# Attention set-up: token load and first norm ahead of the tables, first band between the stacks, first key shift on VectorE

## The chip, the cores and the metric

One core of one Trainium2 chip runs the whole program in one launch. The metric is the device time of the program in microseconds, the median of several runs.

## The reference

The program computes three stages over 8 sequences of 750 tokens of width 192, in float32:

```python
h = top_k_tokens(x)                                   # 525 of 750 tokens of each sequence, by a normed score
h = h + attention(layernorm(h), qkv_w, qkv_b, out_w, out_b, rel_pos_emb)
h = h + kan_layer(kan_layer(layernorm(h), w1), w2)    # spline layers

# attention: 12 heads of 16; rel_emb = rel_pos_emb[clip(s - t, -16, 16) + 16]
attn_scores = einsum('bhtd,bhsd->bhts', q, k)
rel_scores  = einsum('bhtd,tsd->bhts', q, rel_emb)
attn = softmax((attn_scores + rel_scores) * scale)
out  = einsum('bhts,bhsd->bhtd', attn, v) @ out_w.T + out_b
```

## The kernel before

The program has three blocks, one after the other, each with its own tiles and semaphores: `select_and_prepare` (ranks the tokens, writes the kept rows to `sorted_dram`, prepares the spline weights), `attention`, and `spline_layers`. A block begins on all engines when the one before it has ended. Only the beginning of `attention` is changed.

`attention` works batch by batch (b = 0 to 7). The order on each engine is written out by hand, and semaphores alone tie the engines. For a batch:

- `load_tokens` (SP) brings 525 rows into `ht`: four tiles of 128 rows and a tail of 13. `norm_stats` and `norm_moments` (VectorE), `norm_root` (GpSimd) and `norm_scale` (VectorE) give `xn`.
- Jobs on TensorE, each read back by ScalarE or VectorE: X turns `xn` into `xT`; QK j (0 to 7) makes the queries `qf` and keys `kf`, channels on 96 partitions; D i (0 to 4) multiplies the queries by the relative-position table `EB` (`ED` for the tail) into `DS`; V j makes the values; K j is the scores of 128 queries against the 13 tail keys, the first job that reads the stack.
- `shift_keys` (GpSimd) adds a column of the position table `ET` to the keys: low keys `kl`, then high keys in place in `kf`. Two instructions of 96 x 525 each.
- The queries Q, the low keys KLO and the high keys KHI are each split into three bf16 parts in `XP`: `split_a` (ScalarE), `split_b` (VectorE), `split_c` (ScalarE), `split_d` (GpSimd). `XP` has two slots, so KHI takes Q's slot: `split_a` of KHI waits until the parts of Q have been stored.
- `store_parts` writes the parts to `parts_dram` (one DMA each), and `load_stack` brings them back stacked into `QKS`, 6 DMAs of 98.4 KB for each of Q, KLO, KHI and each half c of the heads, 36 in all. The first half of the heads needs 18 of them.
- `spread` (GpSimd) lays `DS` out as rows in `U` (8 bands zb), `store_rows` writes a band to `skew_dram` and `load_band` reads it back skewed into `Z`. `Z` and `U` hold two bands, so band zb+2 waits until band zb has been scored.
- Then 51 steps in 11 groups: four groups of six heads of the first half, three tail groups, four groups of the second half. A step is `pe_score` (L778, L779, L783), `dve_max`, `act_exp`, `pe_turn`, a split and `pe_weigh`. Group g of the first four needs band g; the tail groups and all later ones need the second half of the stack.

In the loop, the preparation of batch b + 1 lies between the steps of batch b. Only for batch 0 does it stand alone, ahead of the first score, in this order: SP issues the weights (`wnat`, which lies in the bytes of `XP`), the biases, six loads of `ET` (transposed, 4-byte elements), then waits for two memsets and loads the tokens of batches 0 and 1, writes zeros into `skew_dram` (952 KB) and into the padding, stores the three parts, loads all 36 pieces of the stack, stores rows 0 and 1 and loads bands 0 and 1. GpSimd fills all tables first, scales the bias, makes `ED` and `EB`, and only then does the first `norm_root`. TensorE, ScalarE and VectorE wait at the start of the block for all tables (`tables` at 5) and all small loads (`setup_in` at 16 * 11).

`mhalf` and `nt_` are small tiles of `norm_root`; `zero` is a view of `U`; `Count.at(b, k)` is the semaphore's value once item k of batch b is done. 

Of the kernel before, what the change touches and what calls it, by code (L numbers as in the profile page):

```python
# [9 lines left out]
ALU = mybir.AluOpType  # L10
# [4 lines left out]
B, N, D = 8, 750, 192  # L15
T = int(N * 0.7)
H, HD = 12, 16
# [11 lines left out]
NT = -(-T // 128)  # L29
# [400 lines left out]
def attention(nc, sb, pb, sem, qkv_w, qkv_b, out_w, out_b, rel, sorted_dram, parts_dram, skew_dram, h2_dram,  # L430
# [130 lines left out]
    stack_in = [Count(sem(f"stack_in{i}"), 16 * 18) for i in range(2)]  # L561
    rows_out = Count(sem("rows_out2"), 16 * 4)
    setup_in = sem("setup_in")
    shifts_ready = sem("shifts_ready")
    zeros_ready = sem("zeros_ready")
    skew_ready = sem("skew_ready")
# [33 lines left out]
    def new_no(b, kind, j):  # L600

        return first_no(kind, j) if b == 0 else job_no(b - 1, kind, j)
# [534 lines left out]
    def load_tokens(sp, b):  # L1137
        rows = sorted_dram[bass.ds(b * N, T), :] if not isinstance(b, int) else sorted_dram[b * N:b * N + T, :]
        sp.dma_start(ht[:, b % 2, 0:NT - 1, :], rows[0:128 * (NT - 1), :].rearrange("(i p) d -> p i d", p=128))\
          .then_inc(ht_in[b % 2].sem, 16)  # L1140
        sp.dma_start(ht[0:TAIL, b % 2, NT - 1, :], rows[128 * (NT - 1):T, :]).then_inc(ht_in[b % 2].sem, 16)

    def store_parts(sp, b, s):
# [29 lines left out]
        nc.gpsimd.tensor_tensor(hres[:, :, :], ht[:, b % 2, :, :], bo[:, :].unsqueeze(1).broadcast_to([128, NT, D]),  # L1173
                                ALU.add).then_inc(hres_ready.sem, 1)

    def shift_keys(pool, b, high):

        if high:
            pool.wait_ge(keys_shifted.sem, keys_shifted.at(b, 1))
        else:  # L1180
            pool.wait_ge(job_free, new_no(b, "QK", 7) + 1)
        for c in range(2):
            nc.gpsimd.tensor_scalar((kf if high else kl)[:, c, :], kf[:, c, :],
                                    ET[:, R - 1:R] if high else ET[:, 0:1], None, ALU.add)\
              .then_inc(keys_shifted.sem, 1)

# [38 lines left out]
    with nc.Block() as block:  # L1225

        @block.sync
        def _(sp):
            sp.dma_start(wnat[:, 0:6, :], qkv_w.rearrange("(j p) d -> p j d", p=HALF)).then_inc(setup_in, 16)
            sp.dma_start(wnat[:, 6:8, :], out_w.rearrange("(j p) d -> p j d", p=HALF)).then_inc(setup_in, 16)  # L1230
            sp.dma_start(bqk[:, :], qkv_b[0:4 * HALF].rearrange("(j p) -> p j", p=HALF),
                         allow_slow_non_contiguous=True).then_inc(setup_in, 16)
            sp.dma_start(bv[:, :], qkv_b[2 * D:3 * D].partition_broadcast(128)).then_inc(setup_in, 16)
            sp.dma_start(bo[:, :], out_b.partition_broadcast(128)).then_inc(setup_in, 16)
            for h in range(NH2):
                sp.dma_start(ET[h * HD:(h + 1) * HD, :], rel.rearrange("r d -> d r"),
                             allow_slow_non_contiguous=True).then_inc(setup_in, 16)
            sp.sem_inc(ut_out.sem, 16)
            sp.sem_inc(zt_in.sem, 16)
            sp.wait_ge(zeros_ready, 2)  # L1240
            load_tokens(sp, 0)
            load_tokens(sp, 1)
            sp.dma_start(skew_dram[:, :, 0:127], zero.rearrange("p (i w) -> p i w", w=127)).then_inc(skew_ready, 16)
            for dram in (h2_dram, x2_dram):
                sp.dma_start(dram[T + TOK:T + TOKP, :], zero[0:TOKP - TOK, 0:D]).then_inc(skew_ready, 16)
            for s in range(3):
                store_parts(sp, 0, s)
            for c in range(2):
                for s in range(3):
                    load_stack(sp, 0, c, s)  # L1250
            for zb in range(2):
                store_rows(sp, 0, zb)
            for zb in range(2):
                load_band(sp, 0, zb)

            def turn(b, more):
                store_rows(sp, b, 2)
                load_band(sp, b, 2)
                store_rows(sp, b, 3)
                store_tail_rows(sp, b)  # L1260
                load_tail_band(sp, b)
# [12 lines left out]
                if more:  # L1274
                    store_parts(sp, b + 1, 0)
                    sp.wait_ge(scored.sem, scored.at(b, TSTEP))
                    load_stack(sp, b + 1, 0, Q)
                load_band(sp, b, 6)
                load_band(sp, b, 7)
                if more:  # L1280
                    store_parts(sp, b + 1, 1)
                    store_parts(sp, b + 1, 2)
                    load_stack(sp, b + 1, 0, KLO)
                    load_stack(sp, b + 1, 0, KHI)
                    store_rows(sp, b + 1, 0)
                    load_band(sp, b + 1, 0)
                    store_rows(sp, b + 1, 1)
                    load_band(sp, b + 1, 1)
                    for s in range(3):
                        load_stack(sp, b + 1, 1, s)  # L1290
                else:
                    store_results(sp, b)

            loop_batches(sp, turn)
            sp.wait_ge(rows_out.sem, rows_out.at(B - 1, 63))

        @block.gpsimd
        def _(pool):
            chain = Chain(pool, pool_chain)
            nc.gpsimd.memset(zero, 0.0).then_inc(zeros_ready, 1)  # L1300
            nc.gpsimd.memset(ht[:, :, :, :], 0.0).then_inc(zeros_ready, 1)
            nc.gpsimd.memset(V[:, NK, :], 0.0).then_inc(tables, 1)
            nc.gpsimd.memset(attn[:, :, :], 0.0).then_inc(tables, 1)
            nc.gpsimd.memset(hres[:, :, :], 0.0).then_inc(hres_ready.sem, 1)
            nc.gpsimd.memset(QM[:, :, :, :], 0.0).then_inc(tables, 1)
            nc.gpsimd.memset(Z[:, 2 * NH2:UT_, :], 0.0).then_inc(tables, 1)
            chain(nc.gpsimd.memset(QZ[:, :, :], 0.0))
            chain(nc.gpsimd.memset(mk[:, :, :], 0.0))
            chain(nc.gpsimd.memset(mhalf[:, :], -0.5))
            chain(nc.gpsimd.memset(hm[:, :], 1.0))  # L1310
            chain(nc.gpsimd.memset(blk[:, :], 1.0))
            chain(nc.gpsimd.memset(VS[:, 0:NK, :, 0:1], 1.0))
# [7 lines left out]
            for c in range(2):  # L1320
                chain(nc.gpsimd.tensor_copy(mk[:, c, c * NH2:(c + 1) * NH2], hm[:, :]))
                chain(nc.gpsimd.tensor_copy(VS[0:TROWS, NK, c * NH2:(c + 1) * NH2, 0:1], blk[:, :].unsqueeze(2)))
            pool.wait_ge(setup_in, 16 * 11)
            chain(nc.gpsimd.tensor_scalar(bqk[:, 0:2], bqk[:, 0:2], -SCALE, None, ALU.mult))
            nc.gpsimd.memset(nt_[:, :], 0.0).then_inc(tables, 1)

            chain(nc.gpsimd.tensor_scalar(ED[:, :], ET[:, :], ET[:, 0:1], None, ALU.subtract))
            for h in range(NH2):
                chain(nc.gpsimd.tensor_scalar(EB[:, h, :], ED[:, :], hm[:, h:h + 1], None, ALU.mult))
            pool.sem_inc(shifts_ready, 1)  # L1330
            pool.sem_inc(normed.sem, 2)
            norm_root(pool, chain, 0, 0)
            repeat_tail_tokens(pool, 0)
            mask_tail_queries(pool, 0)
            split_d(pool, 0, Q)
            shift_keys(pool, 0, 0)
            shift_keys(pool, 0, 1)
            split_d(pool, 0, KLO)
            split_d(pool, 0, KHI)
            pool.wait_ge(skew_ready, 48)  # L1340
            spread(pool, 0, 0)
            spread(pool, 0, 1)
            split_values(pool, chain, 0, 0)
            chain.rewind()

# [47 lines left out]
        @block.scalar  # L1393
        def _(act):
            act.sem_inc(exped.sem, 3)
            act.wait_ge(tables, 5)
            act.wait_ge(setup_in, 16 * 11)
            for j in range(JSETUP):
                read_job(act, "W", j, j, 0, True)
            for k, (kind, j) in enumerate(FIRST_JOBS):  # L1400
                if kind != "V":
                    read_job(act, kind, j, JSETUP + k, 0, True)
                if (kind, j) == ("QK", 5):
                    split_a(act, 0, Q)
# [35 lines left out]
        def _(pe):  # L1440
            pe.sem_inc(turned.sem, 24)
            pe.sem_inc(scored.sem, STEPS)
            pe.sem_inc(weighed.sem, 2)
            pe.wait_ge(setup_in, 16 * 11)
            pe.wait_ge(tables, 5)
            for j in range(JSETUP):
                pe_job(pe, "W", j, j, 0, True)
            for k, (kind, j) in enumerate(FIRST_JOBS):
                pe_job(pe, kind, j, JSETUP + k, 0, True)
            pe_job(pe, "K", 0, JBODY - 1, 0)  # L1450
            for n in range(3):
# [34 lines left out]
        def _(dve):  # L1486
            dve.sem_inc(lo_ready.sem, 2)
            dve.sem_inc(o_read.sem, 2)
            dve.wait_ge(tables, 5)
            dve.wait_ge(zeros_ready, 2)  # L1490
            dve.wait_ge(setup_in, 16 * 11)
            norm_stats(dve, 0, 0)
            norm_moments(dve, 0, 0)
            norm_scale(dve, 0, 0)
            split_b(dve, 0, Q)
            split_b(dve, 0, KLO)
            split_b(dve, 0, KHI)
            for j in range(3):
# [610 lines left out]
```

## Time and profile before

| | us |
|---|---|
| median of 3 runs | 2358.08 (2352.57 to 2360.18) |
| the profiled execution, its own time | 2353.8 |
| its span, first to last instruction | 2352.0 |
| attention block starts | 232.14 |
| first score of batch 0 | 318.44 |
| TensorE busy over the span | 1897.5 (81%) |
| VectorE busy over the span | 1941.6 (83%) |
| ScalarE, GpSimd busy over the span | 1550.8, 549.1 |

Times of the profile count from the start of the span. In the rows, PE is TensorE, PEld its weight loads, DVE VectorE, ACT ScalarE, POOL GpSimd, SPq the DMA issues of SyncE. Between a row's brackets stands how long the engine was idle before it and who ended that.

### The profile page before, as it was taken

How to read it: one execution, taken by the hardware profiler on the slowest of the kernel's cores; microseconds unless marked ns; L12 is line 12 of the kernel's file. 1: busy time of each engine (PE TensorE's matmuls, PEld its weight loads, DVE VectorE, ACT ScalarE, POOL GpSimd, SP SyncE). 2: the span in 40 equal slices, each digit the busy share in tenths (PEclk: the TensorE clock that was granted, in tenths of full speed). 3: DMA queues.
4: the chain of work that ended last, by engine and by line, in shares of the span. 5: the costliest groups of instructions: out<-in, count | busy, mean ns of one | idle time of the engine just before them, and what ended most of it. 6: DMA issues, size and time to landing. Idle time of an engine off the chain costs nothing. (4 is left out here: it accounts for less than half of the span.)

```text
span 2352.0 us, 43632 instructions
## 1 busy us (share of the span) xinstructions
PE 1897.5 (81%) x16810; PEld 1413.3 (60%) x16810; DVE 1941.6 (83%) x3242; ACT 1550.8 (66%) x2324; POOL 549.1 (23%) x822
## 2 busy tenths in 40 slices
PE   0311358888888888898857899999999999999978
PEld 0211247777777777777744466666666666666646
DVE  5954148888888888878845799999999999999997
ACT  4744237676667676767635677777777777777773
POOL 1333524353444444443310000010000210000001
PEclk9655679999999999999977999999999999999999
DMA  4444464656555655646312000000000000000000
GB/s 137 132 110 167 84 135 112 151 121 135 137 132 129 145 125 142 139 118 132 105 35 118 1 6 11 6 16 11 6 11 6 16 11 6 11 6 11 11 1 16
DMA packets 197328, 170.70 MB, mean 73 GB/s; under 512 B 23035, under 2 KB 192946, under 8 KB 195906
## 3 DMA queue, kind: packets, MB, share of 16 engines
q1 hardware_dynamic: 190989, 162.93, 28.8%
q0 software_dynamic: 4608, 4.66, 0.7%
q8 instruction: 134, 2.20, 0.4%
q14 instruction: 72, 0.59, 0.1%
q10 hardware_dynamic: 1525, 0.31, 0.1%
HBM read 98.26 MB, written 69.55 MB: 71 GB/s over the span
## 5 line engine op out<-in xcount | busy, mean ns | idle before, releaser
L1687 PE MATMUL L<-W2S,E 128*128 128x384 f16 x2112 | 523.6, 327 | 22.4 <-DVE low L1772 13.0
L1689 PE MATMUL L<-W2S,E 128*128 128x192 f16 x2112 | 518.9, 247 | 0.0
L1758 DVE TENSOR_TENSOR E<-E,SP 128x3072 f16<-128x3072 f16 x242 | 432.3, 1790 | 0.0
L1014 DVE SCALAR_TENSOR_TENSOR PTL<-TB,PTH 128x512 f16<-128x512 f32 (+1 forms) x496 | 299.0, 611 | 90.8 <-ACT PTH L1007 87.6
L1666 PE MATMUL L<-E,W1S 128*128 128x384 f16 x1056 | 346.3, 328 | 15.3 <-DVE E L1758 12.5
L989 ACT ACTIVATE P<-S,least 128x512 f32<-128x512 f32 x408 | 277.8, 681 | 115.5 <-DVE P L1038 111.4
L1007 ACT ACTIVATE PTH<-TB 128x512 f16<-128x512 f32 (+1 forms) x496 | 265.6, 535 | 133.8 <-PE TB L797 113.9
L1667 PE MATMUL L<-E,W1S 128*128 128x384 f16 x1056 | 346.2, 328 | 0.0
L1668 PE MATMUL L<-E,W1S 128*128 128x384 f16 x1056 | 346.1, 328 | 0.0
L1038 DVE TENSOR_SCALAR_CACHE_REDUCE P<-S,least_tail 128x512 f32<-128x512 f32 x408 | 301.3, 739 | 19.1 <-issue 18.6
L1687 PEld LDWEIGHTS L<-W2S,E 128*128 128x128 f16 x2112 | 207.2, 98 | 163.7 <-DVE E L1758 14.5
L797 PE MATMUL TB<-ident,P 128*128 128x128 f32 x1632 | 263.1, 285 | 1.7 <-ACT P L989 1.7
L1835 ACT ACTIVATE SP<-BS 128x1536 f16<-128x1536 f32 x66 | 97.9, 1483 | 171.9 <-DVE BS L1721 171.9
L1689 PEld LDWEIGHTS L<-W2S,E 128*128 128x128 f16 x2112 | 207.3, 98 | 0.4
L814 PE MATMUL O<-VS,PTH 128*128 128x49 bf16 x1536 | 131.8, 186 | 85.5 <-DVE PTL L1014 82.5
L814 PEld LDWEIGHTS O<-VS,PTH 128*128 128x128 f16 x1536 | 103.7, 97 | 130.6 <-DVE PTL L1014 117.4
L797 PEld LDWEIGHTS TB<-ident,P 128*128 128x128 f32 x1632 | 176.5, 143 | 5.8 <-issue 2.4
L779 PE MATMUL S<-Z,ident 128*128 128x144 f32 (+2 forms) x816 | 178.0, 300 | 0.0
L1854 POOL TENSOR_TENSOR low<-low,p2row 128x576 f32<-128x576 f32 x11 | 29.8, 2707 | 600.5 <-DVE low L1772 600.5
L1666 PEld LDWEIGHTS L<-E,W1S 128*128 128x128 f16 x1056 | 103.8, 98 | 87.1 <-issue 18.0
L1808 ACT ACTIVATE TT<-hid,fold_bias,slope 128x384 f32<-128x384 f32 x176 | 109.7, 694 | 63.0 <-DVE hid L1766 63.0
L779 PEld LDWEIGHTS S<-Z,ident 128*128 128x128 f32 x816 | 143.2, 196 | 10.4 <-issue 0.3
(265 smaller groups left out, 4032.8 us busy)
## 6 DMA issues: line engine op xcount, KB each, us to landing
skew_dram<-U SPq DMA_DIRECT2D x64, 480.0 KB, 5.8
Z<-skew_dram SPq DMA_DIRECT2D x64, 480.0 KB, 4.3
QKS<-parts_dram SPq DMA_DIRECT2D x288, 98.4 KB, 4.6
parts_dram<-XP SPq DMA_DIRECT2D x24, 590.6 KB, 5.3
ST<-in_L_ffn_w_dram SPq DMA_DIRECT2D x4, 1536.0 KB, 18.2
ST<-in_L_ffn_w_dram SPq DMA_DIRECT2D x2, 3072.0 KB, 17.0
w_dram<-W2S SPq DMA_DIRECT2D x2, 3072.0 KB, 17.6
W2S<-w_dram SPq DMA_DIRECT2D x2, 3072.0 KB, 13.6
```

The source lines that it names most:

```text
L779: last = nc.tensor.matmul(out[:, w0:w1], ident[:, :], Z[:, tile, w0 - t0 + REL:w1 - t0 + REL], start=False, stop=True)
L797: last = nc.tensor.transpose(turned_bank(k, 128, KT)[:, 128 * j:128 * (j + 1)], P[:, n % 3, 128 * j:128 * (j + 1)], ident[:, :])
L989: nc.scalar.activation(P[:, n % 3, :], S[:, slot(n):slot(n) + KT], ACT.Exp, bias=least[:, gi % 4, x:x + 1], scale=-1.0).then_inc(exped.sem, 1)
L1007: nc.scalar.activation(PTH[0:rows, k % 2, 0:cols], turned_bank(k, rows, cols), ACT.Copy, scale=PSCALE)\
L1014: nc.vector.scalar_tensor_tensor(PTL[0:rows, k % 2, 0:cols], turned_bank(k, rows, cols), PSCALE, PTH[0:rows, k % 2, 0:cols], ALU.mult, ALU ...
L1038: nc.vector.tensor_scalar(P[:, n % 3, :], S[:, slot(n):slot(n) + KT], least_tail[:, gi % 4, x:x + 1], 3.0e38, ALU.min, ALU.min, accum_out= ...
L1666: nc.tensor.matmul(o, W1S[:, kt, m, 0, :], E[:, e, 0, k, :], start=(kt == 0), stop=False)
L1667: nc.tensor.matmul(o, W1S[:, kt, m, 0, :], E[:, e, 1, k, :], start=False, stop=False)
L1668: last = nc.tensor.matmul(o, W1S[:, kt, m, 1, :], E[:, e, 0, k, :], start=False, stop=last_k)
L1687: nc.tensor.matmul(L2[:, o:o + 2 * D], E[:, slot(u, m), 0, k, t], w, start=(m == 0 and k == 0), stop=False)
L1689: last = nc.tensor.matmul(L2[:, o + D:o + 2 * D], E[:, slot(u, m), 1, k, t], W2S[:, :, m * CP + k, 0, :], start=False, stop=last_k)
L1758: nc.vector.tensor_tensor(out, at, by, ALU.mult).then_inc(basis_ready, 1)
```

## The change

SP loads the tokens of batch 0 first, then the weights, then the tokens of batch 1; the tail rows wait only for a memset of the tail tile. The small loads (`ET`, `bqk`, `bv`, `bo`) are issued by ScalarE. TensorE waits for the weights alone before the weight turns and for the tables before D; ScalarE waits for the scaled bias before QK and for the tables before D; VectorE waits for nothing but the tokens before the norm. GpSimd clears the tail tile, `mhalf`, `nt_`, `zero` and the tail of `V`, does the first `norm_root`, scales the bias, and then fills the tables. SP stores the parts of Q, rows 0 and 1, loads Q's stack for the first half and band 0, then stores KLO and KHI, loads their stacks, band 1, and last the second half. `shift_keys` of batch 0 runs on VectorE after its `split_b` of Q; GpSimd spreads bands 0 and 1 ahead of `split_d` of KLO and KHI. The loop over the batches is unchanged.

```diff
@@ load_tokens
+        if b < 2:
+            sp.wait_ge(ht_padded, 1)
         sp.dma_start(ht[0:TAIL, b % 2, NT - 1, :], rows[128 * (NT - 1):T, :]).then_inc(ht_in[b % 2].sem, 16)
@@ shift_keys
-            nc.gpsimd.tensor_scalar((kf if high else kl)[:, c, :], kf[:, c, :],
+            eng.tensor_scalar((kf if high else kl)[:, c, :], kf[:, c, :],
@@ block.sync
-            sp.dma_start(wnat[:, 0:6, :], ...).then_inc(setup_in, 16)
-            sp.dma_start(wnat[:, 6:8, :], ...).then_inc(setup_in, 16)
-            sp.dma_start(bqk[:, :], ...).then_inc(setup_in, 16)
-            sp.dma_start(bv[:, :], ...).then_inc(setup_in, 16)
-            sp.dma_start(bo[:, :], ...).then_inc(setup_in, 16)
-            for h in range(NH2):
-                sp.dma_start(ET[h * HD:(h + 1) * HD, :], ...).then_inc(setup_in, 16)
+            load_tokens(sp, 0)
+            sp.dma_start(wnat[:, 0:6, :], ...).then_inc(weights_in, 16)
+            sp.dma_start(wnat[:, 6:8, :], ...).then_inc(weights_in, 16)
+            load_tokens(sp, 1)
             sp.sem_inc(ut_out.sem, 16)
             sp.sem_inc(zt_in.sem, 16)
-            sp.wait_ge(zeros_ready, 2)
-            load_tokens(sp, 0)
-            load_tokens(sp, 1)
+            sp.wait_ge(zeros_ready, 1)
             sp.dma_start(skew_dram[:, :, 0:127], zero...).then_inc(skew_ready, 16)
             for dram in (h2_dram, x2_dram):
                 sp.dma_start(dram[T + TOK:T + TOKP, :], zero[0:TOKP - TOK, 0:D]).then_inc(skew_ready, 16)
-            for s in range(3):
-                store_parts(sp, 0, s)
-            for c in range(2):
-                for s in range(3):
-                    load_stack(sp, 0, c, s)
+            store_parts(sp, 0, Q)
             for zb in range(2):
                 store_rows(sp, 0, zb)
-            for zb in range(2):
-                load_band(sp, 0, zb)
+            load_stack(sp, 0, 0, Q)
+            load_band(sp, 0, 0)
+            store_parts(sp, 0, KLO)
+            store_parts(sp, 0, KHI)
+            load_stack(sp, 0, 0, KLO)
+            load_stack(sp, 0, 0, KHI)
+            load_band(sp, 0, 1)
+            for s in range(3):
+                load_stack(sp, 0, 1, s)
@@ block.gpsimd
+            nc.gpsimd.memset(ht[:, :, NT - 1, :], 0.0).then_inc(ht_padded, 1)
+            chain(nc.gpsimd.memset(mhalf[:, :], -0.5))
+            chain(nc.gpsimd.memset(nt_[:, :], 0.0))
             nc.gpsimd.memset(zero, 0.0).then_inc(zeros_ready, 1)
-            nc.gpsimd.memset(ht[:, :, :, :], 0.0).then_inc(zeros_ready, 1)
             nc.gpsimd.memset(V[:, NK, :], 0.0).then_inc(tables, 1)
+            pool.sem_inc(normed.sem, 2)
+            norm_root(pool, chain, 0, 0)
+            pool.wait_ge(setup_in, 16 * 9)
+            nc.gpsimd.tensor_scalar(bqk[:, 0:2], bqk[:, 0:2], -SCALE, None, ALU.mult).then_inc(bias_ready, 1)
             nc.gpsimd.memset(attn[:, :, :], 0.0).then_inc(tables, 1)
...
-            chain(nc.gpsimd.memset(mhalf[:, :], -0.5))
...
-            pool.wait_ge(setup_in, 16 * 11)
-            chain(nc.gpsimd.tensor_scalar(bqk[:, 0:2], bqk[:, 0:2], -SCALE, None, ALU.mult))
-            nc.gpsimd.memset(nt_[:, :], 0.0).then_inc(tables, 1)
...
             pool.sem_inc(shifts_ready, 1)
-            pool.sem_inc(normed.sem, 2)
-            norm_root(pool, chain, 0, 0)
             repeat_tail_tokens(pool, 0)
             mask_tail_queries(pool, 0)
             split_d(pool, 0, Q)
-            shift_keys(pool, 0, 0)
-            shift_keys(pool, 0, 1)
-            split_d(pool, 0, KLO)
-            split_d(pool, 0, KHI)
             pool.wait_ge(skew_ready, 48)
             spread(pool, 0, 0)
             spread(pool, 0, 1)
+            split_d(pool, 0, KLO)
+            split_d(pool, 0, KHI)
             split_values(pool, chain, 0, 0)
@@ block.scalar
-            act.wait_ge(tables, 5)
-            act.wait_ge(setup_in, 16 * 11)
+            for h in range(NH2):
+                act.dma_start(ET[h * HD:(h + 1) * HD, :], ...).then_inc(setup_in, 16)
+            act.dma_start(bqk[:, :], ...).then_inc(setup_in, 16)
+            act.dma_start(bv[:, :], ...).then_inc(setup_in, 16)
+            act.dma_start(bo[:, :], ...).then_inc(setup_in, 16)
             for j in range(JSETUP):
                 read_job(act, "W", j, j, 0, True)
             for k, (kind, j) in enumerate(FIRST_JOBS):
+                if (kind, j) == ("QK", 0):
+                    act.wait_ge(bias_ready, 1)
+                if (kind, j) == ("D", 0):
+                    act.wait_ge(tables, 4)
@@ block.tensor
-            pe.wait_ge(setup_in, 16 * 11)
-            pe.wait_ge(tables, 5)
+            pe.wait_ge(weights_in, 32)
...
+                if (kind, j) == ("D", 0):
+                    pe.wait_ge(tables, 4)
@@ block.vector
-            dve.wait_ge(tables, 5)
-            dve.wait_ge(zeros_ready, 2)
-            dve.wait_ge(setup_in, 16 * 11)
+            dve.wait_ge(ht_padded, 1)
             norm_stats(dve, 0, 0)
             norm_moments(dve, 0, 0)
             norm_scale(dve, 0, 0)
+            dve.wait_ge(tables, 4)
+            dve.wait_ge(setup_in, 16 * 9)
             split_b(dve, 0, Q)
+            shift_keys(dve, 0, 0)
+            shift_keys(dve, 0, 1)
             split_b(dve, 0, KLO)
             split_b(dve, 0, KHI)
```

## Rows read from the trace of the kernel before

**Rows 1.** The page: TensorE's busy tenths in 40 equal slices of the span

```profile
PE   0311358888888888898857899999999999999978
```

**Rows 2.** Timeline of TensorE, 228 to 372: start us, us, engine, line, instruction

```profile
244.21 1.81 PE L669 MATMUL S<-ident,XP 96*96 96x96 f32 x10 [23.76 <-POOL nt_ L1325]
...
251.80 1.09 PE L682 MATMUL spare<-ident,xn 128*96 128x128 f32 x4 [4.83 <-DVE xn L942]
...
263.98 0.83 PE L696 MATMUL TB<-EB,qf 96*128 96x198 f32 x4
...
301.20 0.31 PE L757 MATMUL spare<-QKS 96*128 96x13 bf16 x6 [30.23 <-DMA QKS<-parts_dram]
318.44 0.28 PE L778 MATMUL S<-QKS 96*128 96x144 bf16 x1 [16.93 <-DMA Z<-skew_dram]
...
339.42 0.33 PE L778 MATMUL S<-QKS 96*128 96x400 bf16 x1
```

**Rows 3.** Windows: stretch, us, engines' busy time, PEclk, DMA share, GB/s

```profile
232.00:320.00 88.00, 23.30 (x115) 19.02 (x116) 12.24 (x26) 16.51 (x28) 37.91 (x59) 0.58 0.61 116
```

**Rows 4.** Timeline of SP's issues, 228 to 345

```profile
234.55 3.60 SPq L1236 DMA_DIRECT2D ET<-_L_attn_rel_pos_emb_dram  x6
...
271.09 13.73 SPq L1148 DMA_DIRECT2D parts_dram<-XP  x3
284.87 18.86 SPq L1155 DMA_DIRECT2D QKS<-parts_dram  x36
```

**Rows 5.** DMA issues of 232.1, 271.1 and 326.2: size, us from issue to landing

```profile
XP<-in_L_attn_qkv_w_dram SPq DMA_DIRECT2D x1, 432.0 KB, 3.7
...
parts_dram<-XP SPq DMA_DIRECT2D x1, 590.6 KB, 4.0
...
Z<-skew_dram SPq DMA_DIRECT2D x1, 480.0 KB, 4.2
```

**Rows 6.** Timeline of GpSimd, 228 to 330

```profile
235.61 0.89 POOL L1303 MEMSET attn<- 128x960 f32 x1
...
244.52 2.69 POOL L1329 TENSOR_SCALAR EB<-ED,hm 96x33 f32<-96x33 f32 x6
247.49 0.26 POOL L930 TENSOR_SCALAR var<-moments 128x5 f32<-128x5 f32 x1 [0.28 <-POOL EB L1329]
...
268.96 2.04 POOL L980 TENSOR_TENSOR XP<-aT,XP 96x1050 bf16<-96x1050 f32 x1 [6.91 <-ACT XP L976]
270.99 3.21 POOL L1183 TENSOR_SCALAR kl<-kf,ET 96x525 f32<-96x525 f32 x2
```

**Rows 7.** Timeline of VectorE, 210 to 330

```profile
244.09 1.40 DVE L918 BATCH_NORM_STATS2 stats<-ht 128x6 f32<-128x192 f32 x5 [22.53 <-POOL nt_ L1325]
245.53 0.45 DVE L924 BATCH_NORM_AGGREGATE moments<-stats 128x2 f32<-128x6 f32 x5
250.21 1.53 DVE L942 TENSOR_SCALAR xn<-ht,moments,rstd 128x192 f32<-128x192 f32 x5 [4.24 <-POOL rstd L936]
```

**Rows 8.** Timeline of ScalarE, 218 to 330

```profile
247.01 0.49 ACT L861 ACTIVATE WoT<-TB 96x384 f32<-96x384 f32 x1 [0.26 <-PE TB L674]
...
256.62 0.48 ACT L877 ACTIVATE qf<-S,bqk 96x263 f32<-96x263 f32 x1 [2.16 <-PE S L692]
...
267.82 1.07 ACT L976 ACTIVATE XP<-aT 96x1050 bf16<-96x1050 f32 x1
```

**Rows 9.** Windows over the loads and zeros at the start of the block

```profile
233.00:240.50 7.50, 0.00 (x0) 0.00 (x0) 0.00 (x0) 0.00 (x0) 7.21 (x13) 0.50 0.68 109
240.50:247.50 7.00, 2.77 (x16) 2.48 (x16) 1.85 (x10) 1.89 (x5) 5.41 (x20) 0.50 1.10 254
```

**Rows 10.** Windows over a part store, stack loads, and row stores

```profile
273.00:274.00 1.00, 0.00 (x0) 0.00 (x0) 0.00 (x0) 0.00 (x0) 1.00 (x1) 0.50 0.96 280
292.00:296.00 4.00, 0.00 (x0) 0.00 (x0) 0.00 (x0) 0.00 (x0) 0.00 (x0) 0.50 1.17 154
312.00:313.00 1.00, 0.00 (x0) 0.00 (x0) 0.00 (x0) 0.00 (x0) 0.00 (x0) 0.50 1.15 284
```

More of the change, by code:

```diff
@@ L563, in attention @@
     setup_in = sem("setup_in")
+    weights_in = sem("weights_in")
+    bias_ready = sem("bias_ready")
+    ht_padded = sem("ht_padded")
     shifts_ready = sem("shifts_ready")
@@ L1174, in residual, with shift_keys @@
                                 ALU.add).then_inc(hres_ready.sem, 1)
-    def shift_keys(pool, b, high):
+    def shift_keys(eng, b, high):
         if high:
-            pool.wait_ge(keys_shifted.sem, keys_shifted.at(b, 1))
+            eng.wait_ge(keys_shifted.sem, keys_shifted.at(b, 1))
         else:
-            pool.wait_ge(job_free, new_no(b, "QK", 7) + 1)
+            eng.wait_ge(job_free, new_no(b, "QK", 7) + 1)
         for c in range(2):
-            nc.gpsimd.tensor_scalar((kf if high else kl)[:, c, :], kf[:, c, :],
+            eng.tensor_scalar((kf if high else kl)[:, c, :], kf[:, c, :],
                                     ET[:, R - 1:R] if high else ET[:, 0:1], None, ALU.add)\
@@ L1228, in _ @@
         def _(sp):
[L1229 to L1234, printed above, removed]
-            for h in range(NH2):
-                sp.dma_start(ET[h * HD:(h + 1) * HD, :], rel.rearrange("r d -> d r"),
-                             allow_slow_non_contiguous=True).then_inc(setup_in, 16)
+            load_tokens(sp, 0)
+            sp.dma_start(wnat[:, 0:6, :], qkv_w.rearrange("(j p) d -> p j d", p=HALF)).then_inc(weights_in, 16)
+            sp.dma_start(wnat[:, 6:8, :], out_w.rearrange("(j p) d -> p j d", p=HALF)).then_inc(weights_in, 16)
+            load_tokens(sp, 1)
             sp.sem_inc(ut_out.sem, 16)
             sp.sem_inc(zt_in.sem, 16)
-            sp.wait_ge(zeros_ready, 2)
-            load_tokens(sp, 0)
-            load_tokens(sp, 1)
+            sp.wait_ge(zeros_ready, 1)
             sp.dma_start(skew_dram[:, :, 0:127], zero.rearrange("p (i w) -> p i w", w=127)).then_inc(skew_ready, 16)
@@ L1395, in _ @@
             act.sem_inc(exped.sem, 3)
-            act.wait_ge(tables, 5)
-            act.wait_ge(setup_in, 16 * 11)
+            for h in range(NH2):
+                act.dma_start(ET[h * HD:(h + 1) * HD, :], rel.rearrange("r d -> d r"),
+                              allow_slow_non_contiguous=True).then_inc(setup_in, 16)
+            act.dma_start(bqk[:, :], qkv_b[0:4 * HALF].rearrange("(j p) -> p j", p=HALF),
+                          allow_slow_non_contiguous=True).then_inc(setup_in, 16)
+            act.dma_start(bv[:, :], qkv_b[2 * D:3 * D].partition_broadcast(128)).then_inc(setup_in, 16)
+            act.dma_start(bo[:, :], out_b.partition_broadcast(128)).then_inc(setup_in, 16)
             for j in range(JSETUP):
```

## The prediction, made before the change was run

> **What bounds the kernel now.** I read the page's slices first: TensorE is busy 80% and more from the seventh slice on, and the thin slices lie in front of that [rows 1]. The change touches only the set-up of the attention stage, so I then followed TensorE through that stretch [rows 2]. The reader is to see five dates: weight turns at 244.21, first token turn at 251.80, first relative-position product (D) at 263.98, the first job that needs the stack at 301.20, the first score at 318.44. TensorE works for 23.3 us of the 88 from 232 to 320 [rows 3]; its long waits are 23.8 us for a GpSimd memset, 30.2 us for the stack loads, 16.9 us for the band [rows 2]. Once scores run, each batch's preparation lies inside the steps of the batch before, and nothing later waits for a fixed date. So whatever the first score gains, the end gains too, unless the first batch's steps stall.
>
> The SP issues [rows 4] tell what fills the waits. The stage starts at 232.14 with the weights; nine small loads (the six of ET from 234.55) stand ahead of the tokens; the three part stores are issued from 271.09 to 284.82, the 36 stack loads from 284.87 to 303.7, and the first two bands come behind them all.
>
> **Part 1: tokens and first norm early.** The token load now goes first, at 232.14. Its tail piece waits for a memset of 384 elements a partition, under the 0.89 us that 960 take [rows 6], so it is issued at about 232.7. The nearest load, 432 KB with nothing before it, landed in 3.7 us [rows 5]. I take the tokens landed at 236.4 (between 235.8, that row alone, and 237.5, if loads of the other queue share the engines evenly). Then: statistics and moments 1.89 us (244.09 to 245.98) [rows 7], to 238.3; root on GpSimd 2.7 us (247.49, until the scaling starts at 250.21) [rows 6, 7], to 241.1, GpSimd being idle before it (the memset of 1,905 elements that precedes costs under 1.8 us at the price of attn's); scaling 1.53 us, to 242.7. TensorE's first token turn comes at 242.75 in place of 251.80: **9.0 us earlier**. The weights are issued at 233.2 behind 394 KB, land near 237.5, and their turns and copies take 3.3 us (244.21 to 247.5 [rows 2, 8]), to 241: hidden under the norm, by some 1.7 us.
>
> What could take that back is GpSimd, whose tables now follow the root and the bias. From the attn memset (235.61) to the end of EB (247.2) the same work takes 11.6 us [rows 6], 11.4 without the two small memsets that moved ahead. If it starts at 241.2 it ends at 252.6, and the D jobs want it at 263.98 − 9.05 = 254.9: 2.3 us of cover. The bias and tables start waits for nine loads issued by ScalarE. Six such loads cost 3.60 us of issue on SP [rows 4]; nine cost 5.4, to 237.5, plus 3.7 to land, 241.2. ScalarE has nothing to read before 238, so the issues cost it nothing; behind its wait for the bias stand the QK reads, due at 256.62 − 9.05 = 247.6 [rows 8], also covered. The bound from the other side: the tokens, weights and the 952 KB of zeros now go out together on SP's queue. Before, all these kept the DMA engines busy for 5.1 us (0.68 of 7.5) and then for 7 us [rows 9]: 12.1 us, which from 233.1 ends at 245.2, landed by 246.2. If the small loads finish last, tables end at 257.6 and D is 2.7 us late.
>
> That is the place where the Trainium skill speaks against the change: "DMA: Bandwidth & Descriptors", section "Issuing engines are not separate DMA queues", says that transfers issued by different engines run on the same 16 DMA engines and interleave, so that issuing elsewhere saves only sequencer time. By it the small loads would share with the train and the saving would be nearer that of the first rival than my sum.
>
> **Part 2: keys shifted on VectorE, band pulled forward.** With the shift of 9.05, the split of Q runs at 267.82 → 258.8 on ScalarE [rows 8], 2.04 us on GpSimd from 259.9, ready at 262.0 [rows 6]; SP stores it at 262.05. The key shifts leave GpSimd, where one pair took 3.21 us and two pairs 6.4 at least [rows 6]. On VectorE five scalings of 192 elements take 1.53 us [rows 7]; four of 525 elements cost between 1.2 us (same price each) and 3.3 us (by length). They start after the Q subtraction, at 256.1, and end at 259.4 at worst. ScalarE reaches the low keys at 259.8: hidden either way. The high keys have another condition, which now ends last: their part overwrites Q's, so the store of Q must land, 262.05 + 4.0 [rows 5] = 266.05. High keys are split at 266.1 to 267.2, the low keys' second split stands behind that on ScalarE and ends at 268.2, GpSimd's two last splits at 270.5 and 272.6, in the place of 284.5. That is 12 us earlier, but the queue is then no longer empty: GpSimd meanwhile spreads both first bands, and SP puts rows, Q loads and band 0 ahead of those stores.
>
> So from 262.05 on I count the DMA work that must be through before the first score, one train without gap. Writes and rows at 280 and 284 GB/s in full stretches [rows 10], which I take as 260 with the edges: three part stores 1,814 KB, two row stores 983 KB, band 0 492 KB, 3,289 KB = 12.6 us. Stack loads run at 154 GB/s [rows 10]: 18 loads, 1,814 KB = 11.8 us. Start and last landing: a part store alone took 4.0 us of which 2.2 is its data [rows 5, 10], so 1.8 to 2. Sum 26.4 us: stack complete at 288.5. The same count for the run before: from 282.5, when the low-key store was issued, two stores 4.65, 18 loads 11.8, 2 for the ends, gives 300.9, where the trace has 301.20 [rows 2]. The low-key store is issued at 270.6 while the train is busy with Q loads and band 0 until 274.6: the 4 us by which the compute leads there are cover. (Without it, if the queue were empty, each us of GpSimd's two splits would count.)
>
> First score: 288.5 + 0.5 for the tail job = **289.0 in place of 318.44, 29.4 us earlier**. Bounds of this term: with all writes at 280 GB/s the gain is 0.9 us more, at 240 it is 1.1 less; with the tokens at either end of their range it is 0.6 more or 1.1 less.
>
> **Part 3: what moves into the steps.** Band 1, 18 loads for the second half, and row 2 with band 2 used to lie in front of the first score or beside it. Band 1 needs 1.9 us behind 287.2, ready at 290; group 1 starts six steps after the first score, about halfway to group 2. The second stack (11.8 us) is through at 301, wanted only by the tail groups. Row store 2 follows it, landed at 303.7, and band 2 lands 4.2 us [rows 5] later, 307.9. Group 2 starts 20.98 us after the first score (339.42 − 318.44) [rows 2]: 310.0. Cover 2.1 us, thin but there. I cost part 3 at nothing; without the cover each us late is a us lost.
>
> **Sum.** The profiled execution took 2353.8 us (span 2352.0 and 1.8 around it). 2353.8 − 29.4 = 2324.4. The median of the three runs is 4.3 us above the profiled one, so I expect 2328.7 as a median, say 2328.5.
>
> **The rivals.** (a) The small loads on ScalarE's queue come last: priced above, 29.4 − 2.7 = 26.7, time 2331; for it speaks that the stretch with the small loads moved 109 GB/s at two thirds of full share [rows 9], so they are slow for their size; against it, that they are issued from 232.8 on, ahead of most of the train. 0.15. (b) The train shares better than in file: stack loads are slow at a full DMA share [rows 10], perhaps because they wait rather than move; mixed with stores they could cost nothing until the last store. Then the stack is complete 16.7 us after the last part store as before, less 3.9 for the Q loads already in: 272.6 + 12.8 = 285.4, saving 32.5, time 2326. 0.10. (c) Band 2 or band 1 late: the second stack or row 2 slower than counted; at 4 us beyond the cover the time is 2333. 0.10. (d) On the other side: the transfers moved into the first batch stall it for more than the whole gain. It decides at band 2 landing at 310.0 + 29.4 = 339.4 or later, 31.5 us after my date and later than in the run before; the time would be 2359 and up. Nothing in the bytes allows it. 0.02. (e) The change does nothing: the first score stays at 318 because the DMA train, not compute, sets it and starts no earlier. That needs the Q store at 291, which only holds if D waits 29 us for its tables: 2358, 0.01.
>
> **How the numbers follow.** My forecast 0.62, rivals 0.15, 0.10, 0.10, 0.02, 0.01. The time is that of the forecast. The forecast's own terms span 27 to 31.5; (a) to (c) widen this to 22 and 33; with the 4 us by which runs differ from each other the range is 2320 to 2339. A measurement of this kernel tells 0.3%, 7 us, from no change; every case but (d) and (e) clears it: faster 0.97, same 0.01, slower 0.02.
>
> **What the profile after would show.** Token turns near 242.8; D near 255 (later means (a), and then TensorE waits for EB); key shifts on VectorE of 0.3 to 0.85 us each, ScalarE's high-key split waiting for the part store and not for VectorE; the DMA engines full from 263 to past 300; tail job near 288.6, first score near 289, group 2 21 us later. The prediction is wrong if the first score comes before 285 or after 293, or if group 2 starts more than 23 us behind it.

## The result and the profile after

The changed kernel takes 2335.67 us, median of 4 runs (2334.18 to 2339.05), against 2356.4 of the kernel before: ratio 0.9921, 95% interval 0.9909 to 0.9934. That is 20.7 us by the medians and 18.6 by the ratio. 2328.5 was forecast, 7 us below the time measured, which lies inside the range of 2320 to 2339.

The profiled execution took 2336.9 us (span 2335.1). Its attention block begins at 234.31, 2.2 us later than in the trace of before, through the first stage, which is unchanged. So all dates below count from the block's start (232.14 and 234.31).

| from the block's start, us | before | forecast | after |
|---|---|---|---|
| first statistics (tokens landed) | 12.0 | 4.3 | 6.4 |
| first token turn | 19.7 | 10.6 | 12.7 |
| bias scaled (small loads landed) | 11.5 | 9.1 | 16.5 |
| EB done | 15.1 | 20.5 | 29.5 |
| first D | 31.8 | 22.8 | 29.7 |
| store of Q | 39.0 | 29.9 | 39.4 |
| tail job (stack complete) | 69.1 | 56.4 | 66.7 |
| first score | 86.3 | 56.9 | 66.9 |
| group 2 | 107.3 | 77.9 | 87.6 |

The first score gained 19.4 of the 29.4 us forecast, and group 2 the same: nothing was paid back in the steps. The whole miss lies ahead of the store of Q. From the store of Q to the first score the forecast had 27.0 and the trace has 27.4.

TensorE's timeline after answers to [rows 2]:

```profile
243.12 1.83 PE L672 MATMUL S<-ident,XP 96*96 96x96 f32 x10 [20.19 <-DMA XP<-in_L_attn_out_w_dram]
...
246.97 1.09 PE L685 MATMUL spare<-ident,xn 128*96 128x128 f32 x4 [1.06 <-DVE xn L945]
...
263.98 1.66 PE L699 MATMUL TB<-EB,qf 96*128 96x198 f32 x4 [4.08 <-POOLq L1332]
...
301.03 0.31 PE L760 MATMUL spare<-QKS 96*128 96x13 bf16 x6 [27.41 <-DMA QKS<-parts_dram]
301.19 0.28 PE L781 MATMUL S<-QKS 96*128 96x144 bf16 x1
...
321.89 0.33 PE L781 MATMUL S<-QKS 96*128 96x400 bf16 x1
```

The waits for the memset and for the band (16.9 us) are gone. D has a new one: 4.08 us for GpSimd, and the same four matmuls then take 1.66 us in place of 0.83. The windows say why; the last three figures of a row are the granted clock, the DMA share and GB/s:

```profile
256.00:260.00 4.00, 3.90 (x18) 2.58 (x16) 0.26 (x1) 2.79 (x6) 3.10 (x13) 1.00 0.00 0
260.00:262.00 2.00, 0.00 (x0) 0.00 (x0) 1.96 (x4) 0.41 (x1) 1.91 (x2) 1.00 0.00 0
262.00:264.00 2.00, 0.02 (x1) 0.05 (x1) 0.80 (x2) 0.00 (x0) 1.55 (x5) 0.60 0.00 0
264.00:266.00 2.00, 2.00 (x6) 2.00 (x7) 0.00 (x0) 0.26 (x1) 1.09 (x3) 0.50 0.00 0
```

The granted clock is at full speed (2.4 GHz) in the last QK jobs, from 256 to 260, and falls to half (1.2 GHz) in the idle stretch from 260 to 264. GpSimd's timeline answers to [rows 6]:

```profile
242.67 0.26 POOL L933 TENSOR_SCALAR var<-moments 128x5 f32<-128x5 f32 x1 [5.80 <-DVE moments L927]
...
250.83 0.25 POOL L1309 TENSOR_SCALAR bqk<-bqk 96x2 f32<-96x2 f32 x1 [5.49 <-DMA bo<-in_L_attn_out_b_dram]
...
259.39 4.40 POOL L1331 TENSOR_SCALAR EB<-ED,hm 96x33 f32<-96x33 f32 x6
...
271.62 2.04 POOL L983 TENSOR_TENSOR XP<-aT,XP 96x1050 bf16<-96x1050 f32 x1 [6.53 <-ACT XP L979]
```

The reader is to see the idle 5.49 us ahead of the bias, with all tables queued behind it, and EB at 4.40 us in place of 2.69. One of EB's six instructions has most of that, 1.63 us where its undisturbed neighbours take 0.37:

```profile
259.87 1.63 POOL L1331 TENSOR_SCALAR EB<-ED,hm 96x33 f32<-96x33 f32 x1
```

VectorE (answers to [rows 7]):

```profile
240.70 1.40 DVE L921 BATCH_NORM_STATS2 stats<-ht 128x6 f32<-128x192 f32 x5 [16.57 <-DMA ht<-sorted_dram]
...
245.38 1.54 DVE L945 TENSOR_SCALAR xn<-ht,moments,rstd 128x192 f32<-128x192 f32 x5 [2.81 <-POOL rstd L939]
259.75 1.25 DVE L975 TENSOR_TENSOR aT<-qf,XP 96x1050 f32<-96x1050 f32 x1 [12.83 <-ACT XP L970]
260.91 0.92 DVE L1188 TENSOR_SCALAR kl<-kf,ET 96x525 f32<-96x525 f32 x2
261.87 0.93 DVE L1188 TENSOR_SCALAR kf<-kf,ET 96x525 f32<-96x525 f32 x2
```

The row at 259.75 is VectorE's `split_b` of Q, a subtraction, and it lies beside that slow EB instruction. The four key shifts take 1.85 us together on VectorE. ScalarE's issues, the landing of its DMAs, and its split of the high keys:

```profile
234.38 4.92 ACTq L1395 DMA_DIRECT2D ET<-_L_attn_rel_pos_emb_dram  x6
239.32 2.43 ACTq L1397 DMA_DIRECT2D bqk<-in_L_attn_qkv_b_dram  x1
241.78 0.67 ACTq L1399 DMA_DIRECT2D bv<-in_L_attn_qkv_b_dram  x1
242.49 0.53 ACTq L1400 DMA_DIRECT2D bo<-in_L_attn_out_b_dram  x1
...
278.10 1.08 ACT L970 ACTIVATE XP<-kf 96x1050 bf16<-96x1050 f32 x1 [5.59 <-DMA parts_dram<-XP]
```

```profile
bo<-in_L_attn_out_b_dram ACTq DMA_DIRECT2D x1, 96.0 KB, 8.3
...
bqk<-in_L_attn_qkv_b_dram ACTq DMA_DIRECT2D x1, 1.5 KB, 10.2
```

Before, the same loads landed 3.4 and 3.5 us after their issue. SP after, the train of transfers (answers to [rows 4]):

```profile
273.75 0.33 SPq L1153 DMA_DIRECT2D parts_dram<-XP  x1
275.80 1.44 SPq L1108 DMA_DIRECT2D skew_dram<-U  x2
278.04 3.41 SPq L1160 DMA_DIRECT2D QKS<-parts_dram  x6
281.49 0.43 SPq L1120 DMA_DIRECT2D Z<-skew_dram  x1
282.52 2.32 SPq L1153 DMA_DIRECT2D parts_dram<-XP  x2
289.94 5.48 SPq L1160 DMA_DIRECT2D QKS<-parts_dram  x12
```

Windows over the same train, with the last three figures as above:

```profile
286.00:288.00 2.00, 0.00 (x0) 0.00 (x0) 0.00 (x0) 0.00 (x0) 1.86 (x3) 0.50 1.11 332
290.00:292.00 2.00, 0.00 (x0) 0.00 (x0) 0.00 (x0) 0.00 (x0) 0.40 (x1) 0.50 0.58 140
296.00:298.00 2.00, 0.00 (x0) 0.00 (x0) 0.00 (x0) 0.00 (x0) 0.00 (x0) 0.50 1.18 136
```

### The profile page after: what moved, and what is told of

Its sections match the earlier page's. It is cut to its first block and busy times, and to the rows that moved or that the text cites. A ratio compares the mean times of both kernels' runs of the same rounds, so it can differ in the third digit from the quotient of the medians.

```text
span 2335.1 us, 43631 instructions
## 1 busy us (share of the span) xinstructions
PE 1902.9 (81%) x16810; PEld 1416.8 (61%) x16810; DVE 1947.5 (83%) x3246; ACT 1550.5 (66%) x2324; POOL 527.9 (23%) x818
## 5 line engine op out<-in xcount | busy, mean ns | idle before, releaser
L1697 PE MATMUL L<-W2S,E 128*128 128x384 f16 x2112 | 524.9, 328 | 21.7 <-DVE low L1782 11.8
L1017 DVE SCALAR_TENSOR_TENSOR PTL<-TB,PTH 128x512 f16<-128x512 f32 (+1 forms) x496 | 298.9, 611 | 90.8 <-ACT PTH L1010 87.6
L1864 POOL TENSOR_TENSOR low<-low,p2row 128x576 f32<-128x576 f32 x11 | 23.8, 2168 | 609.8 <-DVE low L1782 609.8
```

Of the source, the lines that this page charges most:

```text
L1017: nc.vector.scalar_tensor_tensor(PTL[0:rows, k % 2, 0:cols], turned_bank(k, rows, cols), PSCALE, PTH[0:rows, k % 2, 0:cols], ALU.mult, ALU ...
L1697: nc.tensor.matmul(L2[:, o:o + 2 * D], E[:, slot(u, m), 0, k, t], w, start=(m == 0 and k == 0), stop=False)
```

## The experiments

Each is timed against the kernel before on the same chip. "Saved" is 2355 us times one less the ratio; for the changed kernel that is 18.6 us.

**Which half of the change brought the time.** `part2_only` has the set-up of the kernel before up to D and the changed order behind it; `part1_only` the other way round.

```diff
 part2_only (against the kernel before)
-            for s in range(3):
-                store_parts(sp, 0, s)
...
+            store_parts(sp, 0, Q)
+            for zb in range(2):
+                store_rows(sp, 0, zb)
...
+            shift_keys(dve, 0, 0)
+            shift_keys(dve, 0, 1)
```

> The set-up of the kernel before up to D, with the changed order behind it (key shift on VectorE, spreads ahead of the last splits, rows and band 0 ahead of the low keys' store). Theory: the early tokens gained nothing (the changed kernel stored Q 39.4 us after its block began, the kernel before 39.0), and the whole gain is the new order: saves 20 us, median about 2336, first score 66.5 us after the block's start. Rival: the early tokens brought their 9 us and the order was over-priced: saves 11 to 12 us, median about 2345.

Measured: 2335.78 us, ratio 0.9918 (0.9904 to 0.9933), saved 19.3. D at 266.06 and the first score at 301.41, 32.3 and 67.6 us after the block's start (233.78).

```profile
266.06 0.83 PE L696 MATMUL TB<-EB,qf 96*128 96x198 f32 x4
...
301.41 0.28 PE L778 MATMUL S<-QKS 96*128 96x144 bf16 x1
```

> The changed set-up up to D, with the order of the kernel before behind it. Theory: nothing gained, median within 2 us of the kernel before (2356), Q stored 39 to 40 us after the block's start and the first score 47 us behind that. Rival: 9 us gained, median about 2347.

Measured: 2355.94 us, ratio 1.0004 (0.9995 to 1.0013). Q was stored 38.7 us after the start, and the first score came 47.3 us later. Both as the theory had it: within these intervals the early tokens are worth nothing as the change makes them, and the order behind D is worth all of it.

**Why the early tokens gained nothing.** Two ways to take GpSimd's tables off D's path.

```diff
 small_loads_first (against the changed kernel)
-            load_tokens(sp, 1)
             sp.sem_inc(ut_out.sem, 16)
             sp.sem_inc(zt_in.sem, 16)
+            sp.wait_ge(setup_in, 16 * 9)
+            load_tokens(sp, 1)
             sp.wait_ge(zeros_ready, 1)
 tables_before_bias (against the changed kernel)
-            pool.wait_ge(setup_in, 16 * 9)
-            nc.gpsimd.tensor_scalar(bqk[:, 0:2], bqk[:, 0:2], -SCALE, ...).then_inc(bias_ready, 1)
             nc.gpsimd.memset(attn[:, :, :], 0.0).then_inc(tables, 1)
...
+            pool.wait_ge(setup_in, 16 * 9)
+            nc.gpsimd.tensor_scalar(bqk[:, 0:2], bqk[:, 0:2], -SCALE, ...).then_inc(bias_ready, 1)
             chain(nc.gpsimd.tensor_scalar(ED[:, :], ET[:, :], ET[:, 0:1], None, ALU.subtract))
```

> The changed kernel, but SP waits for the nine small loads before it issues the tokens of batch 1 and the zeros. Theory: the small loads were late (16.5 us after the block's start) because they shared the engines with that traffic; they land within 10 us, the tables no longer hold D, TensorE has no gap ahead of D and keeps its full clock: first score 7 us earlier than in the changed kernel, median about 2329. Rival: the small loads are slow in themselves or in ScalarE's issue: they still land 14 us or more after the start and at most 2 us are gained, 2334.

Measured: 2328.78 us, ratio 0.9886 (0.9869 to 0.9903), saved 26.8. With nothing else of SP's behind the weights, the bias comes 11.5 us after the start in place of 16.5. ScalarE still needs 8.8 us to issue the nine loads (8.6 in the changed kernel); what shrank is the landing of the last three, 2.8 to 4.4 us after issue in place of 8.3 to 10.2. The first score comes 63.8 us after the start, 3.1 earlier than in the changed kernel and not 7. That trace is of a run of 2334.17 us; the six runs go from 2323.05 to 2334.94, and no trace shows the quicker ones.

```profile
243.69 0.27 POOL L1310 TENSOR_SCALAR bqk<-bqk 96x2 f32<-96x2 f32 x1 [0.53 <-DMA bo<-in_L_attn_out_b_dram]
...
252.49 2.71 POOL L1332 TENSOR_SCALAR EB<-ED,hm 96x33 f32<-96x33 f32 x6
```

```profile
243.19 5.20 DVE L945 TENSOR_SCALAR xn<-ht,moments,rstd 128x192 f32<-128x192 f32 x5 [2.81 <-POOL rstd L939]
```

> The changed kernel, but GpSimd fills the tables that need no load before it waits for the small loads and scales the bias. Theory: it was the order behind that wait that held D: the tables are done at 253.3 on the changed kernel's clock, the bias at 253.6 (1.7 us late for the first QK read), EB near 256.9, D follows QK without a gap at about 261 and at the full clock: 5 us gained, median about 2331. Rival: the bias, being late, holds the QK jobs and gives the gain back: under 2 us, 2334 to 2336.

Measured: 2329.68 us, ratio 0.9894 (0.9879 to 0.9909), saved 25.0. D follows QK without a gap and at full clock, 28.6 us after the start in both kernels (0.83 us again). Against the 18.6 us of the changed kernel each mend alone recovers 6.4 to 8.2 us by the ratios, and 3.1 and 3.4 us at the first score of the traces. Both traces hold the same surprise: the scaling of the first norm, 1.54 us in the changed kernel, takes 5.20 and 4.79 us, now that GpSimd's memsets start beside it. The next run takes them apart.

```diff
 xn_alone (against small_loads_first)
             norm_root(pool, chain, 0, 0)
+            pool.wait_ge(xn_ready, 1)
             pool.wait_ge(setup_in, 16 * 9)
```

> small_loads_first, and GpSimd waits for the end of the first scaling (xn) before it goes on to the bias and the tables. There the scaling took 5.20 us in place of 1.53, while GpSimd filled its tables. Theory: the two engines shut each other out; with GpSimd idle the five scalings take 1.5 us again, TensorE's first token turn and D come 3.5 us earlier than in small_loads_first (D 25 us after the block's start in place of 28.6), tables end about 1 us ahead of that; median about 2325.5. Rival: the scaling was slow from the DMA landing beside it, or the tables now hold D: the scaling stays over 4 us or D comes no earlier than 28 us, median 2329 or more.

Measured: 2330.62 us where 2325.5 was expected, ratio 0.9889 (0.9874 to 0.9904), no different from small_loads_first. The mechanism is shown: with GpSimd idle the scaling is short again, and transfers beside it don't lengthen it, as it took 1.54 us in the changed kernel too, at a DMA share of 1.25 (244 to 246). Its worth is not shown:

```profile
244.02 1.54 DVE L945 TENSOR_SCALAR xn<-ht,moments,rstd 128x192 f32<-128x192 f32 x5 [2.80 <-POOL rstd L939]
```

```profile
258.21 0.83 PE L699 MATMUL TB<-EB,qf 96*128 96x198 f32 x4
...
294.35 0.31 PE L760 MATMUL spare<-QKS 96*128 96x13 bf16 x6 [29.15 <-DMA QKS<-parts_dram]
294.51 0.28 PE L781 MATMUL S<-QKS 96*128 96x144 bf16 x1
```

The scaling is at 1.54 us and D at 25.6 us after the start (232.62), 3.0 earlier. But the stack is complete 29.0 us after the store of Q (265.32), where small_loads_first needed 27.9, so the first score gains 1.9, and group 2 follows it by 21.7 us, 0.7 more than there. The 95% interval of a ratio is 3.5 us wide to either side.

**The order of the train.**

```diff
 band0_behind_klo (against xn_alone)
-            load_band(sp, 0, 0)
             store_parts(sp, 0, KLO)
+            load_band(sp, 0, 0)
             store_parts(sp, 0, KHI)
```

> xn_alone, and SP issues band 0 between the stores of the low and the high keys instead of ahead of both. Theory: the low keys' parts land 2 us earlier and band 0 fills the two microseconds in which the DMA engines ran dry (share 0.58 from 290 to 292 in the changed kernel): first score 1 to 1.5 us earlier than in xn_alone, median about 2324.3. Rival: the train is the same length, as it holds the same bytes: no difference.

Measured: 2327.52 us, ratio 0.9867 (0.9853 to 0.9881), and once more on another chip:

> band0_behind_klo once more, as the base of the next two on the same chip: 2324 to 2331, first score 58.3 us after the block's start.

2322.21 us (2320.79 to 2324.05) against 2353.90, ratio 0.9871 (0.9854 to 0.9887). This kernel has the lowest ratios of the study, 31 us under the kernel before and about 12 under the changed one. First score 58.3 and 54.6 us after the start; the first is 3.6 us earlier than in xn_alone, where 1 to 1.5 were expected. The stack is complete 25.8 and 24.6 us after the store of Q, against 27.3 to 29.0 in the kernels of the old order, of which xn_alone is the slowest; so the order gains 1.5 us or more there, and a part of the 3.6 is xn_alone's own.

```profile
274.11 0.30 SPq L1153 DMA_DIRECT2D parts_dram<-XP  x1
274.45 0.51 SPq L1120 DMA_DIRECT2D Z<-skew_dram  x1
276.12 0.73 SPq L1153 DMA_DIRECT2D parts_dram<-XP  x1
279.80 6.87 SPq L1160 DMA_DIRECT2D QKS<-parts_dram  x12
```

The low keys' stack loads are issued 5.7 us behind their store; in the changed kernel it was 7.4 (282.52 to 289.94), and the DMA engines ran at a share of 0.58 from 290 to 292.

**The key shift.**

```diff
 shift_on_gpsimd (against the changed kernel)
             split_d(pool, 0, Q)
+            shift_keys(pool, 0, 0)
+            shift_keys(pool, 0, 1)
             pool.wait_ge(skew_ready, 48)
...
-            shift_keys(dve, 0, 0)
-            shift_keys(dve, 0, 1)
 shift_only (against the kernel before)
-            shift_keys(pool, 0, 0)
-            shift_keys(pool, 0, 1)
...
+            shift_keys(dve, 0, 0)
+            shift_keys(dve, 0, 1)
```

> The changed kernel with the two key shifts back on GpSimd, behind its split of Q. Theory: the shift on VectorE is worth little inside the new order, since the train of transfers covers the compute: GpSimd spreads the bands 6.6 us later and stores the high keys at about 287 in place of 284.5; the stack is complete 2 to 3 us later, less up to 1 us for D (EB no longer beside VectorE's shifts): median 2337 to 2339. Rival: the shift's 7 us are on the path in full: median about 2342.5.

Measured: 2344.72 us, ratio 0.9945 (0.9928 to 0.9961), saved 13.0: nearer the rival's number than mine. Its six runs lie in two groups, 2340.8 to 2341.3 and 2348.2 to 2352.1, so the size is uncertain, and the trace is of the upper one (2350.96). First score 74.6 us after the start (233.93).

```profile
273.71 0.33 SPq L1153 DMA_DIRECT2D parts_dram<-XP  x1
281.82 2.45 SPq L1108 DMA_DIRECT2D skew_dram<-U  x2
284.33 3.44 SPq L1160 DMA_DIRECT2D QKS<-parts_dram  x6
```

The rows of the first bands wait for GpSimd, which shifts keys until 280.7, and SP, which issues in order, holds Q's stack loads behind them: 284.33 in place of 278.04. All of the train behind the store of Q starts 6 us late, so no cover is left.

> The kernel before with nothing changed but the two key shifts, which run on VectorE behind its subtraction for Q. Theory: the high keys' split then waits for the store of Q (landed 4 us after its issue, at 275.2), the last part store goes out at 281.8 in place of 284.5, and the first score comes 2.7 us earlier: median about 2352, ratio 0.9988. Rival: the full 6.4 to 7 us of the shifts come off: median 2348.

Measured: 2354.25 us, ratio 0.9988 (0.9979 to 0.9997), saved 2.8, as the theory had it (in the trace the tail job comes 2.6 us earlier and the first score, which waits for the band, 1.5). In the old order the shift hurts only the last two part stores; in the new order, put ahead of the spreads, it holds everything. The shift alone (2.8) and the order alone (13.0) add up to 15.8, and part 2 as a whole saved 19.3; with 2 to 4 us of interval on each, it is not shown that they are worth more together.

**The queue of the small loads, and one row less.**

```diff
 small_loads_on_sync (against band0_behind_klo)
             sp.dma_start(wnat[:, 6:8, :], ...).then_inc(weights_in, 16)
+            for h in range(NH2):
+                sp.dma_start(ET[h * HD:(h + 1) * HD, :], ...).then_inc(setup_in, 16)
+            sp.dma_start(bqk[:, :], ...).then_inc(setup_in, 16)
+            sp.dma_start(bv[:, :], ...).then_inc(setup_in, 16)
+            sp.dma_start(bo[:, :], ...).then_inc(setup_in, 16)
...
-            sp.wait_ge(setup_in, 16 * 9)
...
-            for h in range(NH2):
-                act.dma_start(ET[h * HD:(h + 1) * HD, :], ...).then_inc(setup_in, 16)
...
 row1_behind_stack (against small_loads_on_sync)
-            for zb in range(2):
-                store_rows(sp, 0, zb)
+            store_rows(sp, 0, 0)
...
             load_stack(sp, 0, 0, KHI)
+            store_rows(sp, 0, 1)
+            load_stack(sp, 0, 1, Q)
             load_band(sp, 0, 1)
...
```

> band0_behind_klo with the nine small loads on SP's queue again, behind the first tokens and the weights and ahead of the second batch's tokens and the zeros, with no wait between. Theory: on ScalarE's queue they share the engines with the first tokens, which landed 6.4 to 6.8 us after the block's start; behind them in one queue the tokens land 2 us earlier (first statistics about 4.7 us after the start), the small loads still land by 11 us, and the first score comes 2 us earlier: 2 us faster than band0_again. Rival: the tokens need 6.4 us whatever runs beside them: no difference.

Measured: 2327.28 us, ratio 0.9892 (0.9876 to 0.9909), against 0.9871 of band0_again: my theory missed. The statistics began 4.8 us after the start, but so they did in band0_again (4.4), with the loads on ScalarE; over the kernels with that set-up it was 4.4 to 6.8. So these runs don't tell what delays the tokens. The small loads landed later (bias at 12.4 us, 10.7 in band0_again), which pushed the end of EB beside VectorE's work, its subtraction for Q above all, and D waited 2.4 us for it:

```profile
244.65 0.25 POOL L1317 TENSOR_SCALAR bqk<-bqk 96x2 f32<-96x2 f32 x1 [2.96 <-DMA bo<-in_L_attn_out_b_dram]
...
253.23 4.20 POOL L1339 TENSOR_SCALAR EB<-ED,hm 96x33 f32<-96x33 f32 x6
```

> small_loads_on_sync, with the store of row 1 moved behind the loads of the first half of the stack, and band 1 behind the first six loads of the second half. Theory: the train of transfers ahead of the first score is a sum of bytes; 492 KB less at 260 GB/s start it 1.9 us earlier, and band 1 lands about 9 us after the first score, as the seventh step needs it: 1.5 to 2 us faster than small_loads_on_sync. Rival: band 1 is late and the second group waits: the first score comes earlier, the end does not.

Measured: 2327.10 us, ratio 0.9885 (0.9868 to 0.9902), the same as small_loads_on_sync. The first score came 57.5 us after the start, 0.7 earlier than there in place of 1.9, and the median shows none of it. Band 1 was not late: group 2 came 20.7 us behind the first score in both.

## Why the prediction was right and where it was wrong

**Direction and size.** Faster, by 20.7 us for 29.4. The time is inside the range, but the account behind it did not hold. The saving was put at 22 to 33 us with the rivals in, and 18.6 to 20.7 were measured; the time came inside because the forecast reckoned from 2358.1 us, 1.7 above the median of the comparison, and had 4 us for the scatter of runs on top. That is luck. The prediction also called itself wrong if the first score came after 293: by the clock of the trace of before it came at 299.0 (66.9 us after the start). Of its two parts, the first was put at 9.05 us and brought nothing (store of Q at 39.4 us, 39.0 before); the second was put at 20.4 and brought 19.9.

**Tokens and norm.** The tokens landed 6.4 us after the start, in place of 4.3, and all up to the first token turn moved with them: 7.0 us gained of 9.05. What delays them is open (4.4 to 6.8 over the runs).

**The small loads: the step that failed.** The prediction put the start of the tables at the landing of the nine small loads. "Nine cost 5.4, to 237.5, plus 3.7 to land, 241.2" gave the bias at 9.1 us; it came at 16.5. Both terms were mis-sized. Nine issues took 8.6 us on ScalarE, and the last ones landed 8.3 to 10.2 us after issue. The bound from the other side, 14.1 us, was too short as well. This is rival (a), which had a chance of 0.15: its sign, TensorE waiting for EB, is in the trace, but its price, D 2.7 us late, was far too low. small_loads_first shows the cause of the late landing: with the later traffic of SP held back, the bias comes at 11.5. That is what the Trainium skill, "DMA: Bandwidth & Descriptors", section "Issuing engines are not separate DMA queues", says of transfers from different engines; this trace agrees, and more strongly than I let it count. The slow issue is another matter: it stays at 8.8 us in small_loads_first, and its cause is open.

**GpSimd's tables.** Counted at 11.4 us from the bias, they took 13.0, since the lateness moved EB beside VectorE's work (4.40 for 2.69). The Trainium skill, "SBUF — State Buffer", section "Who interferes with whom", has VectorE and GpSimd share one pair of ports, held by one for a whole instruction; the traces agree: EB took 4.40 and 4.20 us beside VectorE's work and 2.69 to 2.71 away from it, the norm's scaling 5.20 and 4.79 beside memsets and 1.54 without. What shut EB out was less the key shifts than the subtraction for Q: in the changed kernel 1.26 of the 1.7 us fell on the one EB instruction beside it, and in part1_only, where the shifts are on GpSimd, EB still took 3.77:

```profile
256.19 3.77 POOL L1328 TENSOR_SCALAR EB<-ED,hm 96x33 f32<-96x33 f32 x6
```

```profile
257.15 1.26 DVE L975 TENSOR_TENSOR aT<-qf,XP 96x1050 f32<-96x1050 f32 x1 [12.75 <-ACT XP L970]
```

**D.** The cover of 2.3 us was used up: D came 6.9 us later than forecast. Of these, 4.1 are TensorE's wait for GpSimd; the other 2.8 it was late itself, 2.1 of them with the tokens. It then cost 2.7 us more, which no term of mine had: TensorE idled 4 us and did the D jobs at half clock, so that from D to the store of Q went 9.8 us in place of 7.1. 6.9 + 2.7 = 9.6 is the miss at the store of Q, and 4.1 + 2.7 = 6.8 of it came with the small loads. That the clock accounts for the 2.7 us is read from the rows (matmuls of 1.66 us at half clock, 0.83 at full clock in both mends, and 7.1 us again from D to the store of Q).

**The train.** 26.4 us from the store of Q to the complete stack; measured 27.3, and 27.7 to 29.0 in the other kernels with the same order. That the sum came so near is in part luck. "One train without gap" was not so: the low keys' stack loads waited for their store, and the DMA share fell to 0.58. The last stack loads ran at 136 to 154 GB/s, not at 154. Stores and band made up for it, with 332 GB/s from 286 to 290 where 260 was taken. The shift's price (0.3 to 0.85 us each) was right, 0.46 measured, and the high keys waited for the store of Q, as said. Where the shifts run matters more than "hidden either way" suggests: on GpSimd, ahead of the spreads, they cost 5.7 us by the ratios and 7.7 at the first score.

**The steps.** Costed at nothing, and in this trace it was: group 2 came 20.7 us behind the first score (20.98 before). In the traces of part2_only and xn_alone it came 21.9 and 21.7 us behind. Band 2 was issued at 317.17, 4.7 us ahead of its use where the forecast had 6.3.

## What to carry to other kernels

Work moved earlier gains only up to the next thing that the late engine waits for: before moving a chain, list what stands behind each wait on its engine (here all of GpSimd's tables behind nine small loads), and give the transfers that it waits for the DMA engines first. Where a stage is set by transfers, sum the bytes at the measured rate of each kind, and add the waits of a load for the store that it reads; without them the sum was 0.9 to 2.6 us short here. Size the loss when a cover fails by more than the lateness: the engine behind may have lost its clock, and late work may land beside another engine that shuts it out.

## What the runs showed of the hardware that was not expected

- Six loads of 4-byte elements took 4.0 to 5.3 us to issue on ScalarE, and 5.27 on SP behind the tokens and the weights; in the kernel before, on SP behind the weights and the biases, they took 3.60. One of 384 elements took 2.0 to 2.8 on ScalarE and 0.44 to 0.49 on SP.
- VectorE's scaling of 5 x 192 elements went from 1.54 to 5.20 us beside GpSimd's memsets, which only write; one GpSimd instruction of 33 elements went from 0.37 to 1.63 us beside VectorE's subtraction of 1050.
- TensorE's granted clock fell from full to half within the 4 us for which it waited ahead of D.
